# Ones for the key ring written in pieces behind the first norm, the choice router's statistics in three parts, and semaphores cleared inside the next stage

**Trace summary.** The page is one execution under the profiler, slowest core; times in us unless marked ns, Lnnn a source line. Parts: engine busy times, 40 slices in busy tenths (PEclk is TensorE's granted clock), DMA queues, the critical chain, the costliest instruction groups (busy, mean ns, idle before and its releaser), DMA issues. The chain is left out here.

```text
span 3781.3 us, 59884 instructions
## 1 busy us (share of the span) xinstructions
PE 3270.7 (86%) x21158; PEld 2124.3 (56%) x21158; DVE 2248.8 (59%) x5457; ACT 1496.5 (40%) x2151; POOL 860.1 (23%) x1125
## 2 busy tenths in 40 slices
PE   5698999799999868999479889789969999938993
PEld 5542333378888735665446556578844333337882
DVE  5889888533214376776521189753378988655334
ACT  0145777522233235666112123233324777704441
POOL 0100000011123210000056533034320000036636
PEclk9898999899999988999589999889988999959997
DMA  6173343122256244332534310124526222136766
GB/s 223 56 217 101 108 107 101 53 91 90 71 174 224 94 129 129 84 73 53 178 58 93 56 58 18 53 97 147 155 95 173 66 59 65 36 118 201 244 205 191
DMA packets 280828, 429.70 MB, mean 114 GB/s; under 512 B 45862, under 2 KB 204646, under 8 KB 279142
## 3 DMA queue, kind: packets, MB, share of 16 engines
q1 hardware_dynamic: 174934, 246.62, 22.7%
q0 software_dynamic: 38912, 92.32, 8.7%
q10 hardware_dynamic: 66704, 87.05, 6.6%
HBM read 239.08 MB, written 185.60 MB: 112 GB/s over the span
## 5 line engine op out<-in xcount | busy, mean ns | idle before, releaser
L1123 DVE TENSOR_REDUCE a_nm<-a_pR 128x1 f32<-128x512 f32 (+3 forms) x1536 | 869.5, 617 | 98.9 <-PE a_pR L952 50.7
L1074 ACT ACTIVATE a_P<-a_pST 128x1024 f32<-128x1024 f32 (+3 forms) x768 | 693.0, 917 | 329.5 <-PE a_pST L979 205.3
L952 PE MATMUL a_pR<-a_kl,a_ql 64*128 64x512 bf16 (+3 forms) x1536 | 545.3, 371 | 28.1 <-PEq L537 19.9
L973 PE MATMUL a_pST<-a_ql,a_kl 64*128 64x512 bf16 (+3 forms) x1536 | 424.6, 358 | 2.1 <-ACT a_P L1074 1.3
L979 PE MATMUL a_pST<-a_qr,a_kr 35*128 35x512 bf16 (+3 forms) x1536 | 419.0, 354 | 0.0
L952 PEld LDWEIGHTS a_pR<-a_kl,a_ql 64*128 64x128 bf16 x1536 | 144.1, 94 | 432.2 <-DVE a_nm L1123 245.2
L1020 PE MATMUL a_pO<-a_P,a_V 128*17 128x512 f32 (+3 forms) x3072 | 363.3, 545 | 1.4 <-ACT a_P L1074 1.3
L918 POOL CAST a_mm<-a_nm 128x16 bf16<-128x16 f32 x96 | 20.4, 213 | 1349.1 <-issue 942.7
L2648 PE MATMUL m0s_pY<-m0s_W,m0s_hT 128*128 x768 | 177.3, 385 | 0.2 <-issue 0.2
L979 PEld LDWEIGHTS a_pST<-a_qr,a_kr 35*128 35x128 bf16 x1536 | 142.0, 95 | 58.1 <-issue 1.8
L2107 PE MATMUL m3s_pH<-m3s_W,m3s_xTs 128*128 x704 | 172.3, 388 | 1.4 <-issue 1.4
(11 more groups left out here) (543 smaller groups left out, 6698.3 us busy)
## 6 DMA issues: line engine op xcount, KB each, us to landing
a_ql<-a_dq SPq DMA_DIRECT2D x192, 128.0 KB, 3.0
m0s_rows<-expert_rows SPq DMA_DIRECT2D x48, 512.0 KB, 4.2
m3s_rows<-expert_rows SPq DMA_DIRECT2D x88, 256.0 KB, 3.3
expert_y<-m3s_ysb ACTq DMA_DIRECT2D x88, 256.0 KB, 3.8
a_dq<-a_qp SPq DMA_DIRECT2D x72, 256.0 KB, 4.5
a_dk<-a_kp SPq DMA_DIRECT2D x72, 256.0 KB, 2.8
a_kl<-a_dk SPq DMA_DIRECT2D x96, 128.0 KB, 3.3
a_kl<-a_dk SPq DMA_DIRECT2D x192, 64.0 KB, 3.2
```

The source lines that it names most:

```text
L952: last = nc.tensor.matmul(o[:, 0:keys], a.ql[own_rows(j), slot, j // 2, t * P:(t + 1) * P], a.kl[own_rows(j), slot, j // 2, 0:keys], start ...
L973: nc.tensor.matmul(pST[:, pair, j, lo:S], a.kl[own_rows(j), n % RING, pair, kt * P:(kt + 1) * P], a.ql[own_rows(j), n % RING, pair, lo:S], ...
L1074: nc.scalar.activation(Pb[:, k % 2, 2 * pair:2 * pair + 2, lo:S], pST[:, pair, :, lo:S], ACT.Exp, scale=float(DH) ** -0.5).then_inc(s.exp, 1)
L1123: nc.vector.tensor_reduce(nm[:, step % 2, t, j:j + 1], bank(unit)[:, 0:keys], AX.X, ALU.max, negate=True).then_inc(s.used_dve, 1)
```

**Starting point.**

| | before |
|---|---|
| median of 3 | 3784.15 us (3778.78 to 3789.24) |
| the profiled execution, its own time | 3783.0 us |
| its span in the trace | 3781.3 us |
| mean granted TensorE clock | 0.924 |
| PE busy | 3270.7 us (86%) |
| DVE busy | 2248.8 us (59%) |
| ACT busy | 1496.5 us (40%) |
| POOL busy | 860.1 us (23%) |
| ones rows of `kr`, one half (L560, L562) | 5.2 us each, two in each of three stages |
| statistics in the choice router (L1603) | 10.6 us, 32 tiles |

**Computes.**

```python
x = x + tanh(g_xattn[0]) * L0_xattn(layernorm(x), ctx, ctx)      # channel attention
x = x + tanh(g_ffn[0])   * L0_ffn(layernorm(x))                  # head attention "a0", then experts "m0"
x = x + tanh(g_xattn[1]) * L1_xattn(layernorm(x), ctx, ctx)      # head attention "a1", causal
x = x + tanh(g_ffn[1])   * L1_ffn(layernorm(x))                  # expert choice "m1"
x = x + tanh(g_xattn[2]) * L2_xattn(layernorm(x), ctx, 32)       # top-32 attention "t2"
x = x + tanh(g_ffn[2])   * L2_ffn(layernorm(x))                  # experts "m2"
x = x + tanh(g_xattn[3]) * L3_xattn(layernorm(x), ctx, ctx)      # head attention "a3", biased
x = x + tanh(g_ffn[3])   * L3_ffn(layernorm(x))                  # experts "m3"

def _layernorm(x, eps=1e-05):
    m = mean(x, -1); v = var(x, -1)
    return (x - m) / sqrt(v + eps)

def L1_ffn(x):                                    # 8 experts, k = 128 of 512 tokens each
    probs = softmax(einsum('bsd,ed->bse', x, choice_w))
    G, I = top_k(swapaxes(probs, -1, -2), k)
    ...
```

**Modification.** Three things. In the projections of the three head attentions, GpSimd waits until the first batch is normed (`s.xn`), and then writes the ones rows of `kr` as 12 pieces of 32 x 1024 in place of two of 32 x 6144; the causal masks come behind them. In the choice router the statistics and the chain behind them are done for batch 0, then for batches 1 and 2 ahead of the norm of batch 1, then for batches 3 to 7 ahead of the norm of batch 3. The block that cleared a stage's semaphores is gone: SyncE clears them in the stage that follows, after the loads it issues there, and only the last stage's are cleared in a block of their own at the end.

```diff
@@ projecting_heads, gpsimd @@
                 nc.gpsimd.memset(a.V[:, :, :, :, DH:VW], 1.0).then_inc(s.const, 1)
                 pool.wait_ge(s.const, 1)
-                nc.gpsimd.memset(a.kr[KR:HALF], 1.0).then_inc(s.const, 1)
-                pool.wait_ge(s.const, 2)
-                nc.gpsimd.memset(a.kr[HALF + KR:P], 1.0).then_inc(s.const, 1)
-                pool.wait_ge(s.const, 3)
+                pool.wait_ge(s.xn, 1)
+                for r in range(RING):
+                    for j in range(2):
+                        rows = slice(j * HALF + KR, j * HALF + HALF)
+                        nc.gpsimd.memset(a.kr[rows, r], 1.0).then_inc(s.const, 1)
+                pool.wait_ge(s.const, 1 + 2 * RING)
@@ choosing, vector @@
-                for t in range(TT):
-                    last = nc.vector.bn_stats(w.stats[:, t, :], g.x[:, t, :])
-                step(last)
-                mean_rstd(nc, step, w)
+                def statistics(lo, hi):
+                    for t in range(lo * NT, hi * NT):
+                        last = nc.vector.bn_stats(w.stats[:, t, :], g.x[:, t, :])
+                    step(last)
+                    mean_rstd(nc, step, part_of(w, lo * NT, hi * NT))
+
+                statistics(0, 1)
                 for j in range(B):
+                    if j == 1:
+                        statistics(1, 3)
+                    if j == 3:
+                        statistics(3, B)
@@ attending, top_attention, choosing, sparse_experts, grouped_experts: sync, behind its loads @@
+                clear_ended(sp, g)
@@ stage @@
-def stage(nc):
-    with ExitStack() as ctx:
-        taken = []
-        def sem(name):
-            taken.append(ctx.enter_context(nc.semaphore(name)))
-            return taken[-1]
-        yield sem
-        with nc.Block() as block:
-            @block.sync
-            def _(sp):
-                for one in taken:
-                    sp.sem_clear(one)
+def stage(nc, g):
+    own = ExitStack()
+    taken = []
+    def sem(name):
+        taken.append(own.enter_context(nc.semaphore(name)))
+        return taken[-1]
+    g.ended = g.now
+    g.now = (own, taken)
+    yield sem
+    g.ended[0].close()
+
+def clear_ended(sp, g):
+    for one in g.ended[1]:
+        sp.sem_clear(one)
```

More of the change, by code:

```diff
@@ L559, in _ @@
                 pool.wait_ge(s.const, 1)
-                nc.gpsimd.memset(a.kr[KR:HALF], 1.0).then_inc(s.const, 1)
-                pool.wait_ge(s.const, 2)
-                nc.gpsimd.memset(a.kr[HALF + KR:P], 1.0).then_inc(s.const, 1)
-                pool.wait_ge(s.const, 3)
+                pool.wait_ge(s.xn, 1)
[4 more added lines that the diff above has]
+                pool.wait_ge(s.const, 1 + 2 * RING)
                 if causal:
                     nc.gpsimd.memset(a.mask_q[:], 0.0).then_inc(s.const, 1)
-                    pool.wait_ge(s.const, 4)
+                    pool.wait_ge(s.const, 2 + 2 * RING)
                     nc.gpsimd.memset(a.mask_k[:], 0.0).then_inc(s.const, 1)
-                    pool.wait_ge(s.const, 5)
+                    pool.wait_ge(s.const, 3 + 2 * RING)
                     for h in range(3):
@@ L2933, in stage, with clear_last, _ @@
 @contextmanager
-def stage(nc):
-    with ExitStack() as ctx:
-        taken = []
-        def sem(name):
-            taken.append(ctx.enter_context(nc.semaphore(name)))
-            return taken[-1]
-        yield sem
-        with nc.Block() as block:
-            @block.sync
-            def _(sp):
-                for one in taken:
-                    sp.sem_clear(one)
+def stage(nc, g):
[11 more added lines that the diff above has]
+        sp.sem_clear(one)
+def clear_last(nc, g):
+    with nc.Block() as block:
+        @block.sync
+        def _(sp):
+            for one in g.now[1]:
+                sp.sem_clear(one)
+    g.now[0].close()
 def build(nc, dram, out):
@@ L2975, in build @@
         g.s_added = [sem_kept(f"rows_added{n}") for n in range(4)]
+        g.now = (ExitStack(), [])
         prepare(nc, g, sem_kept)
-        with stage(nc) as sem:
+        with stage(nc, g) as sem:
             channel_attention(nc, g, sem)
@@ L2981, in build @@
             g.rstd2 = l0.enter_context(nc.sbuf_tensor("x2_rstd", [P, B * NT], F32))
-            with stage(nc) as sem:
+            with stage(nc, g) as sem:
                 head_attention(nc, g, sem, "a0", "self", laid_out("a0_"), 0)
-            with stage(nc) as sem:
+            with stage(nc, g) as sem:
                 moe_layer(nc, g, sem, 0)
-        with stage(nc) as sem:
+        with stage(nc, g) as sem:
             head_attention(nc, g, sem, "a1", "causal", laid_out("a1_"), 1)
-        with stage(nc) as sem:
+        with stage(nc, g) as sem:
             moe_layer(nc, g, sem, 1)
-        with stage(nc) as sem:
+        with stage(nc, g) as sem:
             top_attention(nc, g, sem)
-        with stage(nc) as sem:
+        with stage(nc, g) as sem:
             moe_layer(nc, g, sem, 2)
-        with stage(nc) as sem:
+        with stage(nc, g) as sem:
             head_attention(nc, g, sem, "a3", "biased", laid_out("a3_"), 3)
-        with stage(nc) as sem:
+        with stage(nc, g) as sem:
             moe_layer(nc, g, sem, 3)
+        clear_last(nc, g)
 def kernel(**inputs):
```

**Effect.** New time over old: 0.9901, so faster.

The kernel after takes 3747.88 us (median of 4; 3740.61, 3741.3, 3754.46 and 3754.74), beside 3782.55 us before on the same chip (also a median of 4): a ratio of 0.9901, 95% interval 0.9885 to 0.9916, so 1.0% faster. The profiled execution is one of the two longer ones, 3754.46 us, with a span of 3752.7 us and a mean granted clock of 0.919; before it was 3783.0 us, 3781.3 us and 0.924.

A forecast was written before the change was run, and what follows sets the result against it. TensorE was taken as busy for 86% of the span, the change acting where it idles, at stage starts and between stages; 24 + 16 - 1 = 39 us off 3784 gave 3745, predicted as 3746 us, range 3733 to 3762.

The forecast's parts named there:

- What was moved did not come back: Head attentions: ones rows behind the first norm save 9.1 us in each of three stages, net 3 x 8 = 24 us.
- the second chain: Head attentions: small operations after the 28 statistics meet the tail of the twelve pieces, giving back about 1 us a stage.
- Clears: Between stages: eight of nine clearing blocks go, about 2 us each, 16 us; SyncE has nothing urgent then.
- Router: Choice router: first norm some 10 us earlier, but batch 3's norm waits, so 0 gained, up to 2 us lost; 1 counted.

**Why the prediction was right, and where a term was off.**

It was said that the kernel would take 3746 us (3733 to 3762), some 39 us less, out of three terms: 24 us from writing the ones rows of the key ring behind the first norm, 16 us from clearing semaphores inside the next stage, 1 us lost by doing the choice router's statistics in three parts. It takes 3747.9 us, ratio 0.9901 (0.9885 to 0.9916).

**The main cause: VectorE's small operations ahead of the first norm no longer wait for GpSimd.** In each of the three head attentions GpSimd wrote ones with two memsets of 5.2 us, just when VectorE worked out the statistics of batch 0. Two tensor_scalar operations on 128x4 then took 4.47 and 5.02 us, where the kernel after needs 0.17 us for each, and TensorE had nothing to do before that norm. With this part alone the kernel took 3764.3 us beside 3787.1 us, ratio 0.9937 (0.9919 to 0.9956), 24 us by the ratio, the largest part of the 35 us between the medians. That it is the running memset and not GpSimd's queue is shown by the same twelve pieces left in the old place: each wait was then at most one piece (0.67 and 0.96 us). Two whole memsets behind the norm gave 3763.8 us, as with pieces, so behind the norm the cutting adds nothing. In the old place the cutting alone pays as well: 3768.9 us, ratio 0.9954 (0.9935 to 0.9972), though the stages gain 13.0 us by it, and 19.5 us by the move.

Which operations wait is plain in the traces: tensor_tensor operations of the same chain took 0.16 us while the first memset ran, and 28 statistics took 9.24 us beside two whole memsets moved behind the norm, as they do alone. One scalar_tensor_tensor shows 4.33 us in the trace of before, but it stood behind the tensor_scalar of 4.47 us and ended with it; beside pieces in the old place the same kind of operation took 0.16 us. The Trainium skill, "SBUF — State Buffer", section "Who interferes with whom", says so: a tensor_scalar or copy in a mode that uses both ports needs the pair that VectorE shares with GpSimd, and whoever comes second is blocked for the whole instruction, while a VectorE operation with two inputs contends only with a GpSimd one that reads SBUF. This case's traces agree, with 5.02 us for a tensor_scalar against 0.16 us for a tensor_tensor beside a memset, which only writes.

**What was moved did not come back: right, but the term was some 4 us too large by the traces.** The step counted 9.1 us a stage less 1 us for the second chain, 24 us for three. The stall that went was 9.0 us in the biased layer. Yet from the first statistics to the attending block the stages got shorter by 7.2, 5.9 and 6.4 us with this part alone, 19.5 us, and by 18.5 us with the whole change. In the biased layer two things took the rest. The second chain, which makes mean and 1/sqrt(var) of the other 28 tiles, met the last pieces (0.97 us for one operation of 0.18) and took 5.59 us, 4.19 in the kernel before: 1.4 us lost where 1 was counted (the twelve pieces took 11.93 us, and 10.4 was the estimate). And TensorE now waits for the last weight load: its first work starts 1.9 us after the norm is done in the whole change, 1.2 us with this part alone, a wait that the prediction did not look for. The timed ratio, 24 us with an interval of 17 to 31, cannot tell 19.5 from 24: that the timed gain equals the term is partly luck.

**Clears: right in size.** It was said that eight blocks of about 2 us each go and that SyncE has time for them later. With this part alone VectorE's waits at seven seams between stages fell from 33.8 to 16.9 us, and the kernel was 16 us faster (3771.6 beside 3787.1 us, ratio 0.9957, 0.994 to 0.9973). Each block had cost the clears themselves plus a meeting of the engines: VectorE stood 1.3 us in the block after the channel attention's stage and 2.2 us in the last.

**Router: the right sign and the wrong size.** The step said that the early start is lost again, because batch 3's norm waits behind 20 statistics and a third chain of small operations, and that 1 us goes. In the router's own stage it is 1.9 us: 60.9 us from first statistics to first pick, 59.0 before, found with the part alone and in the whole change, and 58.9 again with only this part taken out. TensorE turned batch 3 1.9 us later (27.5 us after the first statistics, 25.6 before), and from there both kernels take one batch in 5.0 us. In the whole kernel the part costs more: alone it gave a ratio of 1.0019 (1.0008 to 1.0029), 7 us, and without it the whole change gives 0.9878 (0.9861 to 0.9896) in place of 0.9901 (0.9885 to 0.9916), 9 us, though these two intervals overlap. So the term was mis-sized: 1 us was forecast, some 7 us (3 to 11) was measured. The loss goes together with a lower clock. With the router part alone the mean granted clock of TensorE was 0.915 to 0.918 in all ten executions, and 0.919 to 0.922 in all thirteen of the kernel before on the same chip. In the profile of that run two later stages that it does not touch, the experts of layer 2 and the biased attention, took 352.4 and 547.7 us, 347.8 and 542.3 before, with a mean granted clock of 0.90 and 0.94 where before had 0.92 and 0.96. In the biased attention most of the loss lies in the projections: 125.0 us for 120.5, with TensorE busy for 98.5 us and not 93.7. The stages are read from one profile of each and scatter otherwise too, so where the 5 us beyond the router's own stage lie, and why the clock falls with this part, stays open.

The total still came out near: the two gaining parts alone measured 24 and 16 us, as forecast, and the router part's 7 us in place of 1 leaves 33 us by the sum of the parts, where 35 us lie between the medians. The difference is less than the interval of any one of these ratios. How near 3747.9 came to 3746 is partly luck as well, since the four executions lie in two pairs, near 3741 and 3754 us.

**What to carry to other kernels.**

Look in the timeline for tiny VectorE operations that take microseconds: if they end together with a GpSimd instruction, it is that instruction they waited for, and it belongs beside work that does not contend with it. Move it before you cut it; cutting alone bounds each wait to one piece, but every later tensor_scalar pays it again (3.84 us for four on 128x256, 1.38 us undisturbed). Splitting a preparation so that the first batch starts early pays only if the later batches do not come later: follow the batch at which the downstream engine becomes the limit, and add up the fixed costs (here some 4 us of chain) that each part repeats. Housekeeping between stages that only one engine does is worth doing inside the next stage, while that engine is idle.

**What the runs showed of the hardware.**

The granted clock of TensorE moves the time of stages that no change touched, by as much as the smaller effects here. The windows below are the expert layer of layer 0 before, and with the ones part alone (window, its length, busy us and instructions of PE, PEld, DVE, ACT, POOL, then granted clock, DMA share and GB/s):

```profile
741.20:1334.20 593.00, 532.23 (x2632) 465.04 (x2632) 195.48 (x700) 150.14 (x301) 129.06 (x137) 0.94 0.36 126
```

```profile
734.10:1331.40 597.30, 535.96 (x2632) 467.70 (x2632) 195.18 (x700) 149.97 (x301) 129.03 (x137) 0.93 0.37 125
```

The same 2632 matmuls took 532.2 us at a mean clock of 0.94 and 536.0 us at 0.93, and the stage 593.0 and 597.3 us. Over the executions of the kernel after, the two near 3741 us had a mean clock of 0.923, the two near 3754 us one of 0.919. A difference of 10 us between single profiles of this kernel says nothing until the stages and their clocks have been set side by side.

In the choice router the clock fell at another place, but that is not what lost the early start. Before and after, from the first batch on:

```profile
1826.00:1836.00 10.00, 8.72 (x55) 8.66 (x55) 4.94 (x16) 3.22 (x4) 0.00 (x0) 0.67 0.52 179
1836.00:1866.00 30.00, 28.98 (x139) 28.89 (x138) 6.25 (x18) 6.37 (x12) 0.00 (x0) 0.50 0.71 248
```

```profile
1797.00:1817.00 20.00, 11.21 (x53) 10.71 (x52) 18.76 (x80) 3.41 (x5) 0.00 (x0) 0.50 0.23 78
1817.00:1847.00 30.00, 28.65 (x136) 28.55 (x136) 6.22 (x18) 6.36 (x12) 0.00 (x0) 0.50 0.74 256
```

TensorE was granted 0.67 of full speed in the ten us of its first batches before, with 8.7 us of work in them, and 0.50 after, when waits for norms lay between the batches (11.2 us of work in 20); then both ran at 0.50, the lower of the two levels (1.2 and 2.4 GHz), with TensorE busy for 29.0 and 28.7 of 30 us. Yet TensorE was idle for 3.05 us just before it turned batch 3 after, waiting for the norm: at that point VectorE was late, and the clock cost nothing there.
